# Eight-core two-layer kernel: cumulative-sum stage taken two theta values at a time, drains replaced by semaphore waits

**Profile.** The page is one execution under the profiler, slowest core; times in us unless marked ns, Lnnn a source line. Parts: engine busy times, 40 slices in busy tenths (PEclk is TensorE's granted clock), DMA queues, the critical chain, the costliest instruction groups (busy, mean ns, idle before and its releaser), DMA issues.

```text
span 7788.3 us, 37396 instructions; the slowest of 8 cores (7766.7 to 7788.3 us)
## 1 busy us (share of the span) xinstructions
PE 2860.4 (37%) x8892; PEld 868.1 (11%) x8998; DVE 2091.9 (27%) x4263; ACT 1224.0 (16%) x1846; POOL 315.6 (4%) x358
## 2 busy tenths in 40 slices
PE   0034113312411421104444555534446555555521
PEld 0011001000100100001111211101112111111100
DVE  8843552453355155321100000022220000000021
ACT  0010110110111011011100111123333222222210
POOL 0000000000000000000011111100000000000000
PEclk9995555555555655557777777755557555555566
DMA  2112003102200300235666655500003000000024
GB/s 54 43 26 25 0 0 49 11 0 31 29 0 0 54 6 0 47 86 60 70 75 70 68 61 63 64 5 1 1 1 44 2 4 3 3 3 5 3 40 124
DMA packets 612581, 239.50 MB, mean 31 GB/s; under 512 B 511314, under 2 KB 598994, under 8 KB 612338
## 3 DMA queue, kind: packets, MB, share of 16 engines
q0 software_dynamic: 393760, 116.50, 14.8%
q1 hardware_dynamic: 218610, 120.60, 7.4%
HBM read 284.17 MB, written 25.17 MB: 40 GB/s over the span
## 4 chain that ended last, share of the span: by engine, by line
DMA 26%; PE 25%; DVE 23%; ACT 11%; issue 9%; DVEq 3%; ACTq 1%; another core or an unknown queue 1%; SPq 0%; POOLq 0%; POOL 0%
DMA wstq<-l_wqkvT 7%; ACT ptcol L2008 4%; PE PS L2028 3%; PE PS L2034 3%; PE PS L2004 3%; DVEq L112 3%; DMA maskb<-masksf 3%; PE PS L762 3%; DMA wst<-l_wd 2%; DVE csre L894 2%; DMA wgu<-l_wu 2%; ACT ptw L1820 2%; DMA wgu<-l_wg 2%; PE PS L1942 1%; DMA wfc<-l_wout 1%
## 5 line engine op out<-in xcount | busy, mean ns | idle before, releaser
L912 PE MATMUL PS<-sqt,psum 128*32 128x512 bf16 x128 | 75.0, 586 | 1228.0 <-DVE sqt L907 1228.0
L1625 PE MATMUL PS<-xnb_q,wstq 128*128 128x512 bf16 x1003 | 346.9, 505 | 323.9 <-DMA wstq<-l_wqkvT 300.2
L2008 ACT ACTIVATE ptcol<-PS,negmb 128x2048 bf16<-128x2048 f32 (+15 forms) x256 | 298.9, 1167 | 976.6 <-PE PS L2004 976.6
L2028 PE MATMUL PS<-ptcol,A_tm 128*64 128x512 bf16 (+3 forms) x640 | 257.8, 521 | 475.3 <-DVE ptcol L2012 475.3
L1500 PE MATMUL PS<-xnb,wgu 128*128 128x512 bf16 x1003 | 279.8, 445 | 342.5 <-DMA xnb<-xn 235.3
L2012 DVE TENSOR_TENSOR ptcol<-ptcol,cmask 128x128 bf16<-128x128 bf16 x256 | 57.7, 225 | 1251.0 <-ACT ptcol L2008 1251.0
L2004 PE MATMUL PS<-xn_fm,g 64*128 64x512 bf16 (+3 forms) x640 | 261.5, 526 | 127.5 <-DMA A_fm<-outsb 127.1
L877 ACT ACTIVATE sinb<-frac 128x512 bf16<-128x512 f32 x128 | 80.5, 629 | 1366.2 <-DVE frac L872 1366.2
L2034 PE MATMUL PS<-ptcol,ones1b 128*1 128x512 bf16 (+3 forms) x640 | 270.8, 545 | 0.0
L762 PE MATMUL PS<-xn_fm,wfc 128*128 128x512 bf16 x501 | 220.2, 614 | 101.9 <-DMA wfc<-l_win 49.0
L543 PE MATMUL PS<-xq_fm,wqT 128*128 128x512 bf16 x251 | 56.7, 386 | 495.0 <-DMA wqT<-wq_st 494.7
(11 more groups left out here) (267 smaller groups left out, 4473.4 us busy)
## 6 DMA issues: line engine op xcount, KB each, us to landing
wstq<-l_wqkvT POOLq DMA_DIRECT2D x128, 256.0 KB, 4.4
wfc<-l_win POOLq DMA_DIRECT2D x64, 256.0 KB, 4.3
wgu<-l_wg POOLq DMA_DIRECT2D x32, 512.0 KB, 5.9
wgu<-l_wu POOLq DMA_DIRECT2D x32, 512.0 KB, 6.0
wst<-l_wd POOLq DMA_DIRECT2D x32, 512.0 KB, 6.9
xt<-x SPq DMA_DIRECT2D x16, 512.0 KB
wfc<-l_wout POOLq DMA_DIRECT2D x32, 256.0 KB, 4.5
xt_l<-x SPq DMA_DIRECT2D x16, 512.0 KB
```

What stands on the lines that cost most here:

```text
L1625: e.matmul(_b, _s, _m, start=(_d == 0), stop=(_d == 7)),
L2008: a_p = op("scalar", lambda e, _n=nq * 128, _h=h: e.activation(ptcol[:, 0:_n], PS[:, 0:_n], AF.Exp, bias=negmb2[:, _h:_h + 1], scale=0.125 ...
L2028: e.matmul(PS[0:64, OB0 + _q * 128:OB0 + _q * 128 + _w], _a, _p, start=_st, stop=_sp))
```

**Starting point.**

- time, median of 3 runs: 7795.52 us (7792.91 to 7796.27)
- profiled execution: time, span: 7790.08 us, 7788.3 us
- spans of the 8 cores: 7766.7 to 7788.3 us
- busy: PE, DVE, ACT: 2860.4 us (37%), 2091.9 us (27%), 1224.0 us (16%)
- chain that ended last: DMA, PE, DVE, ACT, issue: 26%, 25%, 23%, 11%, 9%
- granted TensorE clock, mean of core 4: 0.621
- stage of the change: 8 groups in each of 4 chunks, from 775.8 us (first `u_t`) to 3168.7 us (last `y_u`)

**Reference program.**

```python
x5 = x_val[..., None]                     # (B, L, 32, 32, 1)
phi = x5 * theta                          # M = 4 values of theta
cos_b, sin_b = jnp.cos(phi), jnp.sin(phi)
poly = w[0] + w[1] * x5 - w[2] * jnp.square(x5)
p_w = (p * time_w)[..., None]
merged = concat([p_w * poly * cos_b, p_w * poly * sin_b, p_w])
num_re, num_im, den = split(jnp.cumsum(merged, axis=1))
re, im = num_re / den, num_im / den
mean_sq = (sum(re**2) + sum(im**2)) / (2 * H * M)
y = (re * rsq * ns_re) @ W_re + (im * rsq * ns_im) @ W_im
```

**Change tried.** The loop over four m becomes a loop over two pairs. The buffers of the part exist twice (`sqt` four times), `afr` shares the memory of `u_t`, and each step is done for both members of a pair before the next step. The drains are replaced by a semaphore that the last instruction of a step increments and for which the same engine waits. The second square no longer waits for TensorE; the eight matmuls of a pair are issued together behind all four squares, and VectorE waits for those of the first pair ahead of the scans of the second, and for those of the second at the end of the group.

```diff
--- before.py
+++ after.py
@@ -676,21 +676,21 @@
     gate = kb.S("gate", (128, 8 * TC), BF16)
     y_u = kb.S("y_u", (128, 8 * TC), BF16)
     sg_tm = kb.S("sg_tm", (128, 4 * D), BF16)
-    u_t = kb.S("u_t", (128, TC), F32)
-    k_r = kb.S("k_r", (128, TC), F32)
-    frac = kb.S("frac", (128, TC), F32)
-    afr = kb.S("afr", (128, TC), F32)
-    sinb = kb.S("sinb", (128, TC), BF16)
-    cosb = kb.S("cosb", (128, TC), BF16)
+    u_t = [kb.S(f"u_t{p}", (128, TC), F32) for p in range(2)]
+    k_r = [kb.S(f"k_r{p}", (128, TC), F32) for p in range(2)]
+    frac = [kb.S(f"frac{p}", (128, TC), F32) for p in range(2)]
+    afr = u_t
+    sinb = [kb.S(f"sinb{p}", (128, TC), BF16) for p in range(2)]
+    cosb = [kb.S(f"cosb{p}", (128, TC), BF16) for p in range(2)]
     pwx = kb.S("pwx", (128, TC), BF16)
     pol1 = kb.S("pol1", (128, TC), F32)
     pol2 = kb.S("pol2", (128, TC), F32)
     pp = kb.S("pp", (128, TC), BF16)
-    rein = kb.S("rein", (128, TC), BF16)
-    imin = kb.S("imin", (128, TC), BF16)
-    csre = kb.S("csre", (128, TC), BF16)
-    csim = kb.S("csim", (128, TC), BF16)
-    sqt = kb.S("sqt", (128, TC), BF16)
+    rein = [kb.S(f"rein{p}", (128, TC), BF16) for p in range(2)]
+    imin = [kb.S(f"imin{p}", (128, TC), BF16) for p in range(2)]
+    csre = [kb.S(f"csre{p}", (128, TC), BF16) for p in range(2)]
+    csim = [kb.S(f"csim{p}", (128, TC), BF16) for p in range(2)]
+    sqt = [kb.S(f"sqt{p}", (128, TC), BF16) for p in range(4)]
     carr = kb.S("carr", (128, 66), F32)
     l32 = kb.S("l32", (32, 5 * TC), F32)
     skbf = kb.S("skbf", (32, TC), BF16)
@@ -858,76 +858,99 @@
                 out=pp[:], in0=pol2[:], scalar=smalls[:, 20:21], in1=pwx[:],
                 op0=ALU.add, op1=ALU.mult))
             drain("vector")
-            for m in range(4):
-                thc = thdiv[:, c * 4 + m:c * 4 + m + 1]
-                op("vector", lambda e, _x=xvc, _th=thc: e.tensor_scalar(
-                    out=u_t[:], in0=_x, scalar1=_th, scalar2=MAGIC,
-                    op0=ALU.mult, op1=ALU.add))
-                drain("vector")
-                op("vector", lambda e: e.tensor_scalar(
-                    out=k_r[:], in0=u_t[:], scalar1=MAGIC, scalar2=None,
-                    op0=ALU.subtract))
-                drain("vector")
-                v_fr = op("vector", lambda e, _x=xvc, _th=thc:
-                          e.scalar_tensor_tensor(out=frac[:], in0=_x,
-                                                 scalar=_th, in1=k_r[:],
-                                                 op0=ALU.mult,
-                                                 op1=ALU.subtract), "dve")
-                wait("scalar", "dve", v_fr)
-                a_sin = op("scalar", lambda e: e.activation(
-                    sinb[:], frac[:], AF.Sin, bias=0.0,
-                    scale=float(2 * np.pi)), "act")
-                a_abs = op("scalar", lambda e: e.activation(
-                    afr[:], frac[:], AF.Abs, bias=0.0, scale=1.0), "act")
-                kb.drain("scalar")
-                a_cos = op("scalar", lambda e: e.activation(
-                    cosb[:], afr[:], AF.Sin, bias=smalls[:, 4:5],
-                    scale=float(-2 * np.pi)), "act")
+            lastmm = None
+            for mp in range(2):
+                ms = [2 * mp, 2 * mp + 1]
+                g = None
+                for p, m in enumerate(ms):
+                    thc = thdiv[:, c * 4 + m:c * 4 + m + 1]
+                    g = op("vector", lambda e, _x=xvc, _th=thc, _p=p:
+                           e.tensor_scalar(
+                        out=u_t[_p][:], in0=_x, scalar1=_th, scalar2=MAGIC,
+                        op0=ALU.mult, op1=ALU.add),
+                        "dve" if p == 1 else None)
+                wait("vector", "dve", g)
+                for p in range(2):
+                    g = op("vector", lambda e, _p=p: e.tensor_scalar(
+                        out=k_r[_p][:], in0=u_t[_p][:], scalar1=MAGIC,
+                        scalar2=None, op0=ALU.subtract),
+                        "dve" if p == 1 else None)
+                wait("vector", "dve", g)
+                for p, m in enumerate(ms):
+                    thc = thdiv[:, c * 4 + m:c * 4 + m + 1]
+                    g = op("vector", lambda e, _x=xvc, _th=thc, _p=p:
+                           e.scalar_tensor_tensor(
+                        out=frac[_p][:], in0=_x, scalar=_th, in1=k_r[_p][:],
+                        op0=ALU.mult, op1=ALU.subtract),
+                        "dve" if p == 1 else None)
+                wait("scalar", "dve", g)
+                ga = None
+                for p in range(2):
+                    op("scalar", lambda e, _p=p: e.activation(
+                        sinb[_p][:], frac[_p][:], AF.Sin, bias=0.0,
+                        scale=float(2 * np.pi)))
+                for p in range(2):
+                    ga = op("scalar", lambda e, _p=p: e.activation(
+                        afr[_p][:], frac[_p][:], AF.Abs, bias=0.0, scale=1.0),
+                        "act" if p == 1 else None)
+                kb.wait("scalar", "act", ga)
+                a_cos = None
+                for p in range(2):
+                    a_cos = op("scalar", lambda e, _p=p: e.activation(
+                        cosb[_p][:], afr[_p][:], AF.Sin, bias=smalls[:, 4:5],
+                        scale=float(-2 * np.pi)), "act" if p == 1 else None)
                 wait("vector", "act", a_cos)
-                op("vector", lambda e: e.tensor_tensor(rein[:], pp[:], cosb[:],
-                                                       ALU.mult))
-                drain("vector")
-                op("vector", lambda e: e.tensor_tensor(imin[:], pp[:], sinb[:],
-                                                       ALU.mult))
-                drain("vector")
-                ci = (c * 4 + m) * 2
-                op("vector", lambda e, _ci=ci: e.tensor_tensor_scan(
-                    csre[:], rein[:], rein[:], carr[:, _ci:_ci + 1],
-                    ALU.add, ALU.bypass))
-                drain("vector")
-                op("vector", lambda e, _ci=ci: e.tensor_copy(
-                    carr[:, _ci:_ci + 1], csre[:, TC - 1:TC]))
-                op("vector", lambda e, _ci=ci: e.tensor_tensor_scan(
-                    csim[:], imin[:], imin[:], carr[:, _ci + 1:_ci + 2],
-                    ALU.add, ALU.bypass))
-                drain("vector")
-                op("vector", lambda e, _ci=ci: e.tensor_copy(
-                    carr[:, _ci + 1:_ci + 2], csim[:, TC - 1:TC]))
-                kb.drain("vector")
-                v_sq1 = op("vector", lambda e: e.tensor_tensor(
-                    sqt[:], csre[:], csre[:], ALU.mult), "dve")
-                drain("vector")
-                wait("tensor", "dve", v_sq1)
-                op("tensor", lambda e, _c=c, _st=(not msq_started):
-                   e.matmul(pb[6][0:32, :], sb["psum32"][:, _c * 32:(_c + 1) * 32],
-                            sqt[:], start=_st, stop=False), None)
-                msq_started = True
-                remm = op("tensor", lambda e, _m=m, _first=(m == 0):
-                          e.matmul(pb[0][:], wy[:, _m * 128:(_m + 1) * 128],
-                                   csre[:], start=_first, stop=False), "te")
-                wait("vector", "te", remm)
-                v_sq2 = op("vector", lambda e: e.tensor_tensor(
-                    sqt[:], csim[:], csim[:], ALU.mult), "dve")
-                drain("vector")
-                wait("tensor", "dve", v_sq2)
-                is_last = (c == 7 and m == 3)
-                op("tensor", lambda e, _c=c, _L=is_last:
-                   e.matmul(pb[6][0:32, :], sb["psum32"][:, _c * 32:(_c + 1) * 32],
-                            sqt[:], start=False, stop=_L), None)
-                lastmm = op("tensor", lambda e, _m=m:
-                            e.matmul(pb[0][:], wy[:, (4 + _m) * 128:(5 + _m) * 128],
-                                     csim[:], start=False, stop=(_m == 3)), "te")
-                wait("vector", "te", lastmm)
+                for p in range(2):
+                    op("vector", lambda e, _p=p: e.tensor_tensor(
+                        rein[_p][:], pp[:], cosb[_p][:], ALU.mult))
+                    g = op("vector", lambda e, _p=p: e.tensor_tensor(
+                        imin[_p][:], pp[:], sinb[_p][:], ALU.mult),
+                        "dve" if p == 1 else None)
+                wait("vector", "dve", g)
+                if lastmm is not None:
+                    wait("vector", "te", lastmm)
+                for p, m in enumerate(ms):
+                    ci = (c * 4 + m) * 2
+                    op("vector", lambda e, _ci=ci, _p=p: e.tensor_tensor_scan(
+                        csre[_p][:], rein[_p][:], rein[_p][:],
+                        carr[:, _ci:_ci + 1], ALU.add, ALU.bypass))
+                    g = op("vector", lambda e, _ci=ci, _p=p: e.tensor_tensor_scan(
+                        csim[_p][:], imin[_p][:], imin[_p][:],
```

(35 more changed lines are left out.)

**Predicted.** VectorE, never fed ahead, was taken to bound the blocks, so its instructions and waits are on the path. Savings of 10.9 us a block, 349 us over 32 blocks, less some 10 us, gave 7457 us, between 7425 and 7510.

**Effect.** Faster: a run takes 5.0% less time than it did.

| | before | after |
|---|---|---|
| median, 8 runs each | 7795.89 us (7781.53 to 7803.03) | 7400.48 us (7390.68 to 7424.60) |
| ratio, 95% interval | | 0.9499 (0.9486 to 0.9513) |
| profiled execution: span of the slowest core | 7788.3 us | 7389.0 us |
| mean of the 8 spans | 7774.4 us | 7382.8 us |
| one block, first `u_t` to `y_u`, mean of 32 | 46.51 us | 34.92 us |

A block is one of the 32 passes through the pair loop (8 groups in each of 4 chunks). Its times are starts read off the timeline of cores 4 and 7; the second row adds what stands around the pair loop (`y_u`, the expansion matmul, the polynomial).

A forecast was written before the change was run, and what follows sets the result against it.

The forecast's parts named there:

- the order of VectorE's own instructions: In each block, 28 drained VectorE steps become 8 self-waits; 20 times 0.15 us saves 3.0 us a block.
- the wait for TensorE ahead of the second square goes: The square of the imaginary scan no longer waits for TensorE: 1.38 us each time, 5.5 us a block.
- four waits for TensorE, at the end of each m, become one: Waits of 1.38 us each become one of 4.3 us at most at the block's end, saving about 1.2 us.
- ScalarE works on two values of theta in one turn: Six back-to-back activations need 3.7 us where two turns of 2.15 stood, saving 1.2 us a block.
- a wait of VectorE on itself dearer than a drain: VectorE's semaphore waits on itself may cost more than drains; some 10 us taken off the total gain, an estimate.
- matmuls of a block's first pair hide under the work on its second: On TensorE, the first four matmuls of the pair before were to hide under the next pair.
- the busy work itself stays: In the blocks, VectorE's work was to stay unchanged: the same 128 scans of 1.28 us.
- Outside the blocks nothing changes: The rest of the kernel, outside the 32 blocks, was to keep its time; no gain or loss was forecast there.
- The slower case: Each of 256 VectorE self-waits costs 1.5 us, eating 384 us and ending near 7830 us; chance of slower 0.01.

**Why the prediction was wrong.**

The forecast was 7457 us, 339 us faster, between 7425 and 7510; the kernel took 7400 us, 395 us faster (ratio 0.9499). The mechanism and the direction were right. Two terms of the sum were at fault: the one for the order of VectorE's own instructions was too small, and nothing was set down for the rest of the kernel.

**Main cause of the gain: about 210 us from VectorE's waits for TensorE, 31 us from its waits for ScalarE, and 130 us from VectorE's instructions following one another with neither drain nor wait.** The stage has 32 blocks (8 channel groups in each of 4 chunks of positions), each with four values of theta. A block took 46.51 us before and takes 34.92 after, which is 371 us in all. The steps around the pair loop give 3 us more, mostly a small matmul that now runs at the higher clock in some blocks.

| term, us a block | forecast | measured |
|---|---|---|
| the wait for TensorE ahead of the second square goes | 5.5 | 5.54 (177.3 / 32) |
| four waits for TensorE, at the end of each m, become one | 1.2 | 1.0 (177.4 / 32 less 144.3 / 32) |
| ScalarE works on two values of theta in one turn | 1.2 | 0.96 (275.1 / 32 less 244.3 / 32) |
| order of VectorE's instructions | 3.0 | 4.1 (the rest of 11.59) |
| a wait of VectorE on itself dearer than a drain | -0.3 | -0.07 |
| sum | 10.6 | 11.59 |

Over 32 blocks the order is worth 36 us more than forecast, VectorE's waits on itself cost 8 us less and the first row gives 1 us more; the second and third row, forecast a little too high, take 13 us back. The rest of the kernel adds 15 us behind and between the chunks and 3 us around the pair loop. The profiled kernel before also began the stage 3 us later, in the mean of its cores. That accounts for 53 us, the distance between the forecast and the 392 us by which the mean of the 8 spans fell.

- **Waits for TensorE: right.** The prediction said that matmuls of a block's first pair hide under the work on its second; in fact all eight do. When VectorE was made to wait behind each pair, the kernel lost 160 us, and the wait stood there at 4.6 us. With a second buffer for the squares alone the old kernel gained only 93 us: the first wait of 1.38 us goes, but the one behind it grows from 1.38 to 1.94 us. It is the rearrangement into pairs, with buffers for both, that gets the full 210 us.
- **The wait at the end of the block: nearly right, with a slip.** The forecast was 4.3 us at most, for seven starts 0.52 us apart, a last matmul of 0.61 and 0.10 us on either side. These figures add up to 4.45 us, so the saving should have read 1.1 us and not 1.2. Measured were 4.61 us in most blocks, since the matmuls start 0.54 us apart and the first begins 0.14 us behind the square. In some blocks it is shorter, and the mean is 4.51 us.
- **ScalarE: the saving a little high.** Six activations in one turn leave VectorE idle for 3.81 us where 3.7 was forecast.
- **The failed step: "20 times 0.15, 3.0 us a block" for the order.** It counted only drained steps that became undrained. Nine more steps of a block had been waits for TensorE or ScalarE before and are undrained now. Each of them saves, beyond its idle time, the overlap of 0.08 us with the instruction in front, 0.7 us a block. And an undrained step is worth more than 0.15 us: putting a drain behind every instruction again cost 5.64 us a block for 33 such steps, 0.17 us each, and 209 us in the whole kernel (ratio 0.9751 against 0.9499). 20 times 0.17 and 9 times 0.08 are the 4.1 us. Of the 0.17 us some 0.01 is recorded duration of the instructions, so "the busy work itself stays" held only nearly: 24.9 us a block before, 24.6 after. The Trainium skill (VectorE: DVE Perf Modes, section "The DRAIN you can't avoid") says that chaining instructions without semaphores does not get rid of the flush between them. The traces here differ: a square of 0.42 us is followed after 0.33 us with nothing between and after 0.50 with a drain. The same section adds that a next instruction which isn't held starts earlier, and that agrees.
- **The deduction of 10 us for VectorE's waits on itself: not borne out.** With drains in their places the kernel took 7409 us, the same within the intervals, and the blocks differ by 0.07 us, 2 us in all.
- **"Outside the blocks nothing changes": wrong by some 15 us, cause open.** Averaged over the 8 cores, the stretch from the last `y_u` of the stage to the end took 4607.7 us before and 4597.9 after, and the three stretches between the chunks together took 773.8 and 768.1. With all drains back they are 4612.9 and 773.8 us, in the old kernel with two square buffers 4612.3 and 774.8. Where the steps are undrained they are 4600.2 and 769.3 (waiting behind each pair) and 4597.9 and 768.5 (drains for the waits on itself). So in the six profiles both times go with whether the steps of the pair loop are drained. They don't go with the stage's clock: with all drains back its granted clock stays up at 0.53. Behind the stage the instructions are the same in all of these, and the last 2,500 us agree within 2.5 us. Most of the difference lies ahead of that, in the experts' feed-forward part and the next layer's first projection, where TensorE waits for transfers of weights. Why that follows from drains in an earlier stage was not tried.
- **The slower case**, in which each wait of VectorE on itself costs 1.5 us, is ruled out: the step behind one starts 0.10 us after the end of the one in front.

**What to carry to other kernels.**

In a chain where engines take turns, interleave two independent items at each step: it hides the other engine's work under the next pair, and it puts an independent instruction where a drain or wait stood. Count all steps that end up undrained, also those that had been waits, and price each from the starts on the timeline, not from the busy time. Here a second buffer alone moved part of a wait to the next one down the chain (93 us of the 177 came back); the change of order removed it.

**What the runs showed of the hardware.**

- VectorE, 128 x 512 bf16: the next square starts 0.33 us after this one (0.42 us long) with nothing between, 0.50 us with a drain. A carry copy of 0.15 us is followed after 0.07 us with nothing between and 0.23 with a drain. A semaphore wait of the engine on itself costs within 0.02 us of a drain.
- TensorE's clock: behind a burst of eight matmuls (4.4 us at 1.2 GHz) the next expansion matmul took 0.37 us in 13 of core 7's 32 blocks (12 to 16 on the other cores), in the kernel before never under 0.577; the granted clock of one chunk of blocks went from 0.50 to 0.54. It gave some 6 us in all: 0.1 us a block at the end wait (4.51 in the mean, 4.61 in most blocks) and 0.08 at the expansion matmul. The rows of the expansion matmul, before and after (duration ns min/median/max, first and last start us):

```profile
L841 PE MATMUL PS<-rpbf,kexp x32: 578/579/581, 768.2 to 3118.3; 32*128 32x512 bf16 x32
```

```profile
L841 PE MATMUL PS<-rpbf,kexp x32: 371/578/581, 768.8 to 2747.7; 32*128 32x512 bf16 x32
```
